# Opening stage of an attention and whitening kernel: theta and phi of the first image from raw float32 x, g between the score chunks

## The edit

The projections of theta and phi of all 8 tiles are made first, each with one float32 matmul for each channel block straight from the loaded x and unsplit weights, into four single banks. g is made in the same way, one tile at a time between the score chunks, which now alternate between two areas instead of four. phi is rounded in two batches (6 tiles, then 2). x is split only for the two tiles of the next image. The split of the output weights moves from VectorE to GpSimd, the split of g from GpSimd to VectorE, ahead of the last chunk's maximum. All x loads are issued at once, theta's weights are loaded three times into place (two of the loads from ScalarE's queue), and eight small matmuls on a tile of ones run before the first projection.

```diff
-            areas = [ps_st..., ps_oy..., ps_scores[:, 0, :], ps_scores[:, 1, :]]
-            order = [0, 1, None] + list(range(2, LEAD))
+            banks = [ps_scores[:, k // 2, (k % 2) * NT:(k % 2 + 1) * NT] for k in range(4)]
+            areas = [ps_st[:, :, :].rearrange("p a n -> p (a n)"), ps_oy[:, :, :].rearrange("p a n -> p (a n)")]
+            order = [("g", 0), ("chunk", 0), ("chunk", 1), ("g", 1), ("g", 2), ("chunk", 2), ("g", 3), ("chunk", 3),
+                     ("g", 4), ("chunk", 4), ("g", 5), ("chunk", 5), ("g", 6), ("g", 7), ("chunk", 6), ("turn", 0)]
+            order += [("chunk", k) for k in range(7, LEAD)]
+            EARLY = TILES - 2
...
                 @block.tensor
-                    def project(k):      # 12 fp32r matmuls for theta, phi and g of a tile
...
+                    def theta_phi(k):
+                        if k >= 4:
+                            pe.wait_ge(o_thlo, k - 3)
+                            pe.wait_ge(o_phipool, k - 3)
+                        if k == 0:
+                            pe.wait_ge(o_w, 64)
+                        pe.wait_ge(o_x[k], 16)
                         for cc in range(CC):
+                            last = pe.matmul(banks[k % 4], w3[:, cc, :], raw_of(k)[:, cc, :], start=(cc == 0),
+                                             stop=(cc == CC - 1))
                         last.then_inc(o_tp, 1)
+
+                    def project_g(k):
+                        if k == 0:
+                            pe.wait_ge(o_wg, 16)
+                        if k < 4:
+                            pe.wait_ge(o_thlo, k + 5)
+                            pe.wait_ge(o_phipool, k + 5)
+                        else:
+                            pe.wait_ge(o_gpool, k - 3)
                         for cc in range(CC):
+                            last = pe.matmul(banks[k % 4], w_gs[:, cc, :], raw_of(k)[:, cc, :], start=(cc == 0),
                                              stop=(cc == CC - 1))
                         last.then_inc(o_g, 1)
 
                     def scores(k):
                         if k == 0:
-                            pe.wait_ge(o_phi2, TILES)
+                            pe.wait_ge(o_phi2, 2)
                             pe.wait_ge(o_philo, 2)
+                        if k >= 2:
+                            pe.wait_ge(o_z, k - 1)
...
+                    pe.wait_ge(o_ones, 1)
+                    for _ in range(8):
+                        pe.matmul(ps_oy[:, 1, 0:P], ones[:, :], ones[:, :], start=True, stop=True)
                     for k in range(TILES):
-                        project(k)
+                        theta_phi(k)
+                    for kind, k in order:
+                        if kind == "g":
+                            project_g(k)
+                        elif kind == "chunk":
+                            scores(k)
                         else:
                             turn_g()
...
                 @block.scalar
+                    for k in range(TILES - 1):
+                        theta_hi(k)
+                    phi_hi(0, EARLY)
+                    theta_hi(TILES - 1)
+                    phi_hi(EARLY, TILES - EARLY)
+                    split_x(TILES)
+                    split_x(TILES + 1)
+                    for kind, k in order:
+                        if kind == "chunk":
+                            exp_sum(k)
+                        elif kind == "turn":
...
                 @block.vector
+                    for k in range(TILES - 1):
+                        pool_phi(k)
+                        theta_lo(k)
+                    pool_phi(TILES - 1)
+                    phi_lo(0, EARLY)
+                    theta_lo(TILES - 1)
+                    phi_lo(EARLY, TILES - EARLY)
+                    for kind, k in order:
+                        if kind == "g":
+                            pool_g(k)
+                        elif kind == "chunk":
+                            maximum(k)
+                            if k == LEAD - 2:
+                                split_g()
```

More of the change, by code:

```diff
@@ L86, in attention_whitening_kernel @@
         ps_oy = ps("ps_oy", [P, 2, NT])
-        w_t = sb("w_t", [P, CC, DA])
-        w_p = sb("w_p", [P, CC, DA])
+        w3 = sb("w3", [P, CC, P])
         w_tp_hi = sb("w_tp_hi", [P, CC, P], F32R)
@@ L180, in attention_whitening_kernel @@
         o_const = sem("o_const")
+        o_ones = sem("o_ones")
         o_ident = sem("o_ident")
-        o_ones = sem("o_ones")
         o_w = sem("o_w")
@@ L189, in attention_whitening_kernel @@
         o_xhi = sem("o_xhi")
-        o_first_lo = sem("o_first_lo")
         o_xlo = sem("o_xlo")
@@ L202, in attention_whitening_kernel @@
         o_gval = sem("o_gval")
-        o_gsplit = sem("o_gsplit")
+        o_ghi = sem("o_ghi")
+        o_glo = sem("o_glo")
         o_scores = sem("o_scores")
@@ L207, in attention_whitening_kernel @@
         o_row = sem("o_row")
-        w3_hi, w3_lo = w_tp_hi[:, :, :], w_tp_lo[:, :, :]
         first_pool = e_val[0:DA, 0:2, :].rearrange("p r n -> p (r n)")
         def opening():
-            areas = [ps_st[:, :, :].rearrange("p a n -> p (a n)"), ps_oy[:, :, :].rearrange("p a n -> p (a n)"),
-                     ps_scores[:, 0, :], ps_scores[:, 1, :]]
-            order = [0, 1, None] + list(range(2, LEAD))
-            area_of = {k: areas[n % 4] for n, k in enumerate(order)}
+            banks = [ps_scores[:, k // 2, (k % 2) * NT:(k % 2 + 1) * NT] for k in range(4)]
[4 more added lines that the diff above has]
+            EARLY = TILES - 2
             def raw_of(k):
-                if 2 <= k < TILES:
+                if k < 2:
+                    return e_val[:, 2 + 2 * k:4 + 2 * k, :]
+                if k < TILES:
                     room = x_nat[:, k - 2, :, :] if k < 5 else y_val[:, k - 5, :, :]
@@ L228, in tile_cols, with pool_cols @@
                 return slice(k * NT, (k + 1) * NT)
-            def pool_cols(k):
-                return slice(k * P, (k + 1) * P)
+            def pool_cols(k, n=1):
+                return slice(k * P, (k + n) * P)
             with nc.Block() as block:
@@ L239, in _ @@
                     load_x(0)
-                    for dst, src in ((w_t, w_theta), (w_p, w_phi)):
-                        sp.dma_start(dst[:, :, :], src.rearrange("(a p) d -> p a d", p=P)).then_inc(o_w, 16)
+                    sp.dma_start(w3[:, :, 3 * DA:P], w_phi.rearrange("(a p) d -> p a d", p=P)).then_inc(o_w, 16)
+                    sp.dma_start(w3[:, :, 2 * DA:3 * DA], w_theta.rearrange("(a p) d -> p a d", p=P)).then_inc(o_w, 16)
+                    for k in range(1, 3):
+                        load_x(k)
                     sp.dma_start(w_gs[:, :, :], w_g.rearrange("(a p) d -> p a d", p=P)).then_inc(o_wg, 16)
-                    for k in range(1, TILES):
+                    for k in range(3, TILES + 2):
                         load_x(k)
@@ L250, in _ @@
                                          src[a * P:(a + 1) * P].rearrange("(p o) -> p o", o=1)).then_inc(o_rest, 16)
[L251 to L254, removed]
                     for t in range(2):
@@ L265, in _ @@
                 def _(pe):
-                    def project(k):
[L267 to L274, removed]
-                        for cc in range(CC):
[L276 to L288, removed]
@@ L290, in project @@
                         last.then_inc(o_tp, 1)
+                    def project_g(k):
[6 more added lines that the diff above has]
+                            pe.wait_ge(o_gpool, k - 3)
                         for cc in range(CC):
-                            last = pe.matmul(acc_g, w_g_hi[:, cc, :], x_lo[:, slot, cc, :], start=False,
+                            last = pe.matmul(banks[k % 4], w_gs[:, cc, :], raw_of(k)[:, cc, :], start=(cc == 0),
@@ L298, in scores @@
                         if k == 0:
-                            pe.wait_ge(o_phi2, TILES)
+                            pe.wait_ge(o_phi2, 2)
                             pe.wait_ge(o_philo, 2)
-                        acc = area_of[k]
+                        if k % NC == 0:
+                            pe.wait_ge(o_thlo, k // NC + 1)
+                        if k >= 2:
+                            pe.wait_ge(o_z, k - 1)
                         for h in range(2):
-                            last = pe.matmul(acc[:, h * NT:(h + 1) * NT], theta[0:SHIFT, 0, k * P:(k + 1) * P],
+                            last = pe.matmul(areas[k % 2][:, h * NT:(h + 1) * NT], theta[0:SHIFT, 0, k * P:(k + 1) * P],
                                              phi[0:SHIFT, 0, h * NT:(h + 1) * NT], start=True, stop=True)
@@ L309, in turn_g @@
                         pe.wait_ge(o_ident, 4)
-                        acc = area_of[None]
                         for m in range(MB):
-                            last = pe.transpose(acc[:, m * P:(m + 1) * P], g_pool[:, m, :], ident[:, :])
```

(126 more changed lines are left out.)

## The computation

```python
# layer 0, per image (16 images, 64x64 positions, 256 channels)
theta = einsum('bhwc,cd->bhwd', x, w_theta).reshape(B, H * W, -1)        # 4096 x 32
phi = maxpool2x2(einsum('bhwc,cd->bhwd', x, w_phi)).reshape(...)         # 1024 x 32
attn = softmax(einsum('bnd,bmd->bnm', theta, phi), axis=-1)
g = maxpool2x2(einsum('bhwc,cd->bhwd', x, w_g)).reshape(...)             # 1024 x 128
y = sigma * einsum('bhwd,dc->bhwc', einsum('bnm,bmd->bnd', attn, g), w_out) + x
# layer 1, over all 65536 positions of y
f = y - mean
ff = (1 - EPS) * f @ f.T / (n - 1) + EPS * eye(c)
out = (solve_triangular(cholesky(ff), eye(c)) @ f) * gamma + beta
```

## Where the time went without the edit

| | |
|---|---|
| time, median of 3 runs | 2572.21 us (2570.41 to 2573.1) |
| profiled execution | 2571.67 us, span 2570.0 us |
| TensorE busy over the span | 2502.9 us, 97% |
| VectorE / ScalarE / GpSimd busy | 1954.7 / 1712.9 / 1376.4 us |
| TensorE busy in 20 to 30, 30 to 40, 40 to 50, 50 to 60 us | 8.38, 6.64, 6.45, 6.02 us of 10 |
| its granted clock in these four stretches | 1.00, 0.94, 0.84, 0.50 |

### One profiled run, no edit

One profiled execution on the slowest core, in us unless ns is written; L12 is line 12 of the kernel. 1 busy time (PEld: TensorE's weight loads), 2 busy tenths in 40 slices (PEclk: granted clock), 3 DMA queues, 4 the chain that ended last, 5 costly groups with the idle time before them and its releaser, 6 DMA issues. The chain is left out here.

```text
span 2570.0 us, 36882 instructions
## 1 busy us (share of the span) xinstructions
PE 2502.9 (97%) x11256; PEld 1890.6 (74%) x11256; DVE 1954.7 (76%) x2612; ACT 1712.9 (67%) x2974; POOL 1376.4 (54%) x1163
## 2 busy tenths in 40 slices
PE   6999999999999999999999999999999998999998
PEld 4777777777777777777777777777777776888887
DVE  6778787878787878787878787878777874666665
ACT  5677776776767676767777676767676761555555
POOL 4666566666666666666666666666565551111111
PEclk8999999999999999999999999999999999999999
DMA  3344444454545454545444444444544444999995
GB/s 128 100 133 124 131 126 132 133 132 130 135 111 143 114 142 120 141 124 139 126 127 133 124 129 128 127 138 116 149 116 124 105 127 165 328 357 355 355 356 209
DMA packets 191932, 406.84 MB, mean 158 GB/s; under 512 B 89232, under 2 KB 93456, under 8 KB 191760
## 3 DMA queue, kind: packets, MB, share of 16 engines
q1 hardware_dynamic: 155040, 271.07, 33.3%
q0 software_dynamic: 36720, 133.71, 20.4%
HBM read 201.66 MB, written 134.22 MB: 131 GB/s over the span
## 5 line engine op out<-in xcount | busy, mean ns | idle before, releaser
L842 ACT ACTIVATE e_val<-ps_st 128x512 f32<-128x512 f32 x1024 | 594.4, 596 | 370.0 <-PE ps_st L715 368.4
L834 ACT ACTIVATE dump<-ps_scores,neg_max 128x1024 bf16<-128x1024 f32 x503 | 560.0, 1113 | 242.4 <-DVE neg_max L950 239.9
L950 DVE TENSOR_REDUCE neg_max<-ps_scores 128x1 fp32r<-128x1024 f32 x503 | 613.6, 1220 | 101.6 <-PE ps_scores L678 99.5
L1091 POOL TENSOR_TENSOR e_lo<-e_val,e_hi 128x512 fp32r<-128x512 f32 x256 | 329.9, 1289 | 394.7 <-ACT e_hi L851 249.3
L744 PE MATMUL ps_oy<-e_val,g_val 128*128 128x512 f32 x1024 | 524.2, 593 | 0.0
L715 PE MATMUL ps_st<-theta,phi 97*128 97x512 f32 x1024 | 470.7, 460 | 10.5 <-PEq L233 5.7
L1086 POOL CAST e_hi<-e_val 128x512 fp32r<-128x512 f32 x384 | 263.3, 686 | 241.0 <-ACT e_val L842 131.5
L678 PE MATMUL ps_scores<-phi,theta 96*128 96x512 f32 x1006 | 379.5, 458 | 11.7 <-DVE g_pool L918 11.7
L1103 POOL TENSOR_TENSOR y_split<-y_val,y_split 128x1024 fp32r<-128x1024 f32 x127 | 310.9, 2448 | 91.0 <-DVE y_split L1005 91.0
L1073 POOL TENSOR_TENSOR x_lo<-x_raw,x_hi 128x1024 fp32r<-128x1024 f32 x118 | 295.2, 2501 | 61.7 <-ACT x_hi L809 61.7
L678 PEld LDWEIGHTS ps_scores<-phi,theta 96*128 96x128 f32 x1006 | 186.0, 190 | 148.9 <-issue 122.8
(11 more groups left out here) (228 smaller groups left out, 4826.8 us busy)
## 6 DMA issues: line engine op xcount, KB each, us to landing
x_nat<-in_xN SPq DMA_DIRECT2D x128, 512.0 KB, 5.1
y_sum<-y_val POOLq DMA_DIRECT2D x127, 512.0 KB, 5.5
y_spill<-y_val SPq DMA_DIRECT2D x127, 512.0 KB, 3.3
x_raw<-in_xT SPq DMA_DIRECT2D x122, 512.0 KB, 5.6
theta<-y_spill SPq DMA_DIRECT2D x64, 512.0 KB, 6.3
y_split<-y_spill SPq DMA_DIRECT2D x64, 512.0 KB, 6.4
out<-y_val POOLq DMA_DIRECT2D x64, 512.0 KB, 6.1
out<-x_nat POOLq DMA_DIRECT2D x64, 512.0 KB, 6.0
```

The lines of the kernel that those rows point to most:

```text
L834: act.activation(dump[:, k % 2, :], half_of("chunk", k), ACT.Exp, bias=neg_max[:, t % TURNS, j:j + 1].bitcast(F32), accum_out=total[:, t % ...
L842: act.activation(e_val[:, q % RING, :], ps_st[:, q % 2, :], ACT.Exp).then_inc(s_e, 1)
L950: dve.tensor_reduce(neg_max[:, t % TURNS, j:j + 1], half_of("chunk", k), AX.X, ALU.max, negate=True).then_inc(s_max, 1)
L1091: pool.tensor_tensor(e_lo[:, splits(q) % SPLIT_RING, :], e_val[:, q % RING, :], e_hi[:, splits(q) % SPLIT_RING, :].bitcast(F32), ALU.subtr ...
```

## Timing with the edit

The kernel needs nearly the same time, 0.19% less.

| | before | after |
|---|---|---|
| time, median of 20 runs | 2572.84 us (2569.47 to 2575.44) | 2567.52 us (2564.51 to 2569.51) |
| ratio | | 0.9981, 95% interval 0.9974 to 0.9988 |
| span of the profiled execution | 2570.0 us | 2565.1 us |
| first projection starts | 7.12 us | 5.52 us |
| first chunk starts | 38.34 us | 24.75 us |

What follows compares the result with a forecast made beforehand. The change acts only before the main stage, where TensorE is busy 97%; the first chunk's 15.4 us gain, mostly given back in the chunk phase, leaves 5.7 to 5.9 us: 2572.2 - 5.9 = 2566.3 us, range 2562.5 to 2569.8.

Steps and rivals of the forecast that it cites:

- The cost of a float32 matmul: On TensorE, one float32 matmul was put at 0.87 us; theta and phi need two for a tile, 13.9 us in all.
- The first chunk: End of the projections of theta and phi plus a tail of some 3 us: first chunk at 22.9 us, 15.4 us earlier.
- the slow start: First projections of theta and phi: starting at 5.3 us and needing 13.9 us, they end near 20 us with it.
- Most of it is given back: Chunk phase, 15.4 us before, now also holds seven tiles of g, 12.2 us of TensorE; VectorE has 16.5 us.
- The end of the stage: After chunk 6 near 38.5 us: last exponential to 47.4 us, row DMAs land by 47, main stage starts near 48.
- The turn of g: On TensorE between chunk 6 and chunk 7, put at 1.9 us.
- The split of g: On VectorE ahead of the last maximum and exponential, put at about 2.4 us.
- One for one: Main stage keeps TensorE busy 97% of the span, so the opening's gain, 5.7 to 5.9 us, comes off the end.
- The clock at the handover: At the main stage's start, clock left as it was, since TensorE idles some 5 us before it in both kernels.
- The other side: Float32 matmuls at half clock in both phases, g split at twice its time: some 10 us later, 2576 us; slower 0.04.

## Review

### Why the prediction was right where it was, and where its steps missed

The prediction said: the main stage starts 5.7 to 5.9 us earlier, all of it comes off the end, 2566.3 us. Measured were 5.25 us in the profile and 2567.52 us in the median, 5.3 us below the median before (2572.84 us). Of the 1.2 us by which the time was missed, 0.6 us is the base, 2572.2 us of three runs against 2572.84 of twenty. A gain of 0.19% by the ratio and 0.21% by the medians lies on the line between two of its chances (0.58 faster, 0.38 within 0.2%), so the result does not tell between them.

**The main cause.** The change takes g's projection off the path to the first score chunk and puts it between the chunks, where TensorE had been busy 6.64 of 10 us. With all of g ahead of the chunks and everything else of the change kept, the gain is gone: 2572.9 us, ratio to before 1.0007 (0.9998 to 1.0017), against 0.9981 (0.9974 to 0.9988) for the change, and the main stage starts at 55.40 us instead of 48.47. Float32 projections from raw x alone, in the old order and with four chunk areas, brought the main stage 2.0 us forward and no measurable time, ratio 1.0001 (0.9992 to 1.0011). The rest of the 5.25 us, 3.2 us, lies between that kernel and the changed one.

The 6.9 us between g ahead of the chunks and g between them are not all the price of g's place. The change also gives up two of the four chunk areas. In the kernel with float32 in place that alone cost 4.0 us, and g between the chunks covers this wait. Against a kernel that keeps four areas, the move of g is worth no more than about the 3.2 us, and part of these is not g: from the end of the last projection of theta and phi to the first chunk it took 3.8 us with float32 in place (33.59 to 37.37 us) and 2.9 us after the change (21.81 to 24.75 us), where phi is rounded in two batches. That leaves about 2.4 us for g's place, an estimate from these rows, the first of the kernel with float32 in place, the second of the changed one:

```profile
33.59 0.58 ACT L324 CAST theta<-ps_scores 96x512 fp32r<-96x512 f32 x1 [2.34 <-PE ps_scores L273]
```

```profile
21.81 0.69 DVE L382 TENSOR_REDUCE e_val<-ps_scores 32x128 f32<-32x512 f32 x1 [0.31 <-PE ps_scores L274]
```

**The cost of a float32 matmul held.** It was read from the main stage as 0.87 us for 512 columns. In the opening a tile of theta and phi, two matmuls, takes 1.72 us at full clock. An fp32r matmul costs 0.23 us, so one float32 matmul costs 3.7 of them, and the three fp32r matmuls that it stands for are the cheaper ones on TensorE (0.70 us). That is why float32 in place gains so little: 3.44 us of TensorE for a tile instead of 2.8. The Trainium skill, FP8 and Floating Point Precision, TensorE Precision Notes, says that true float32 makes four passes through the array; by that rule an estimate is 4 x 0.23 = 0.92 us, and the trace, with 0.86 us, nearly agrees.

**The first chunk was forecast at 22.9 us and came at 24.75.** The step that failed is the slow start, for which too little was put in. The eight tiles of theta and phi took 16.1 us (5.52 to 21.61 us) where 8 x 1.72 = 13.8 us is full clock, so the slow start cost 2.3 us and 0.8 us had been put in. In the profiled execution the first projections ran with their records 0.85 us apart, the rate of 1.2 GHz, to about 10.2 us, although eight matmuls on ones had kept TensorE busy from 1.12 to 4.9 us. This depends on the execution: a kernel that differs only in splitting g behind the last maximum had 0.43 us from the start and its first chunk at 22.62 us. The Trainium skill, TensorE: Matmul & The Clock Gate, Part 1, says that the number of slow matmuls at the start varies from run to run of one kernel; these traces agree (full rate from the first projection at 5.4 us in one, from about 10.2 us in the other, both with the eight matmuls).

**Most of it is given back: this step held.** 8.3 of 13.6 us went in the chunk phase. A g tile and a chunk take TensorE 2.18 us, where a chunk alone came every 1.13 us with four areas; seven such steps make 7 x 1.05 = 7.4 us, an estimate. With the second channel block of g left out, chunk 6 came 3.4 us earlier, counted from the first chunk, although part of that stretch ran at half clock, so TensorE set that pace and not VectorE. A second cost is hidden: two areas instead of four cost 4.0 us where no g stands between the chunks (18.3 us against 14.3 from the first chunk to the main stage, some 1 us of it half clock), and little beside g, because the wait for the exponential two chunks back is over before the g tile is (the area of the chunk at 35.33 us was free at 34.63).

**The end of the stage.** The turn of g was put at 1.9 us, read from a stretch of the kernel before that ran at half clock; at full clock it took 0.9 us. The two rows, of the kernel before and of the changed one:

```profile
39.74 1.91 PE L312 MATMUL ps_scores<-ident,g_pool 128*128 128x128 f32 x8
```

```profile
40.58 1.09 PE L309 MATMUL ps_scores<-ident,g_pool 128*128 128x128 f32 x8 [0.32 <-DVE g_pool L399]
```

The split of g was put at 2.4 us and took 1.9. A wait of 0.4 us ahead of it, for ScalarE's copy of g out of PSUM, was put at nothing. Together these make the stretch from the first chunk to the end of the last exponential 1.1 us shorter than the forecast, and the first chunk was 1.85 us late: the last exponential was forecast to end at 47.4 us and ended at 48.15, the main stage at 48 and came at 48.47. That misses of opposite sign nearly cancel is luck. Moving the split of g behind the last maximum shortened the stage by 0.66 us and no more, because then the row DMAs, 2.0 us from issue to landing, end it.

**One for one.** 5.25 us at the start of the main stage are 5.1 us at its last float32 matmul and 4.9 us at the end of the profiled span. The clock at the handover was left as it was in the forecast, and that nearly held: full speed returned 8.9 us after the main stage's start before and 9.4 us after it now. The reason given, that TensorE idles some 5 us before it in both (5.72 and 4.72 us), does not fix this. The changed kernel without the matmuls on ones also idles 4.72 us there, but had full speed back 6.8 us after the start: its main stage began 0.6 us later (49.03 us), and its last float32 matmul came 1.3 us earlier (2124.2 us). So 1 to 2 us at the handover and 2 us at the slow start differ between executions, and that two single profiles match the medians this closely is in part luck.

**The other side.** 2576 us was the price of float32 at half clock in both phases. Ahead of the main stage, half clock occurred in the first tiles only: the granted clock of the chunk phase was 1.00 up to 40 us, with TensorE busy all of the last 10 us of these. Where less of g stood between the chunks it did fall, to 0.70 from 25 to 30 us with g's second channel block left out and to 0.54 from 40 to 50 us with all of g ahead of the chunks.

What stays open: what the eight matmuls on ones are worth in the median, and how exactly the 3.2 us between float32 in place and the changed kernel divide between g's new place, rounding phi in two batches and the start of the chunks. These parts were not run one by one.

### What to carry to other kernels

Work that an engine does before a phase in which it waits is worth moving into that phase only up to the idle time there: price the new period per step (here 2.18 us against 1.13) and subtract the difference before counting the gain. When a resource is given up for the move (here two of four PSUM areas), check that the moved work hides the wait it causes. Durations for a sum should come from rows at the clock that the stage will run at: the rows of the turn of g differed by nearly a factor of two (1.91 us at half clock, 1.09 at full).

### What the runs showed of the hardware

- The granted clock reads 1.00 in every stretch up to 20 us, while starts 0.85 us apart (float32 records) and 0.42 us apart (fp32r) show half rate there. At the beginning of an execution the distance between starts tells the rate, not that column.
- Behind 3.4 to 3.8 us of small matmuls on ones and 0.5 to 0.7 us of idle time, the first real matmuls ran at full rate in two executions and at half rate to about 10.2 us in two others.
- The statistics behind the main stage run partly at half clock, by a different amount in each execution. From the last float32 matmul of the main stage to the end it took 439.4 us before, 439.6 after, 441.7 with float32 in place and 443.9 with g split last; the code is the same there. Differences of 2 us in one run's time say nothing about the opening; its milestones in the trace do, once the slow start of that execution is taken off.
- A rounding copy of 128x256 on VectorE took 2.38 us before, from 21.25 to 23.63 us, beside a subtraction on GpSimd that ended at 23.47. A copy of the same shape on VectorE with GpSimd idle took 0.29 us (at 9.94 us after the change). Made by GpSimd itself, the first copy took 0.40 us in the changed kernel and 1.00 us in the one with g split last.
